# Second attention of a four-layer graph network: the kept ones of eight listed values are marked by replacement and compared, in place of counting equal values by scans

## The chip, the cores and the metric

The kernel runs on one core of one Trainium2 chip. The time is the device time of one execution in microseconds (us), as a median over runs. Engines are named TensorE (PE, with its weight loads PEld), VectorE (DVE), ScalarE (ACT), GpSimd (POOL) and SyncE (SP, which issues the transfers here).

## The reference: what is computed

Four graph layers run one after the other on N = 1354 nodes with 256 features, each on the normalized output of the one before. Layer 1 is the one concerned. It runs two steps (s = 0 and 1), and each builds an attention matrix by nucleus selection: of each row of the softmax only the largest probabilities are kept, so many that their sum reaches 0.9.

```python
def _adj_from_feats(Xa, W1, W2, W3):
    logits = (Xa @ W1) @ W2 @ (Xa @ W3).T
    idx = argsort(-logits, axis=1)                    # equal logits keep their order
    csum = cumsum(softmax(sorted logits), axis=1)
    k_i = sum(csum < 0.9, axis=1) + 1                 # so many of each row are kept
    ...
    return softmax(where(keep, logits, -inf), axis=1)

for s in range(2):
    A = _adj_from_feats(Xa, W1, W2, W3)
    ...
    Xa = A @ Xa
```

Two nodes whose rows of Xa are equal have equal columns of logits. After the first step that happens: where one probability of a row is above 0.9, that row of A keeps a single entry, and the row of A @ Xa is a copy of one row of Xa.

## The kernel before

The 1354 rows are cut into T = 11 tiles of 128 partitions (74 in the last). For each step of layer 1, TensorE makes the logits of a tile, VectorE takes their maximum, and ScalarE writes exp(logit - max) into `rows_b` (all 11 tiles stay in SBUF as 128x1354 fp32) with the row sums in `total`. The target mass of a row is `goal` = 0.9 `total`.

**Search.** `search(s)` narrows an interval of values (`low`, `low` times a ratio) by halving its logarithm FAST[s] times (7 for s = 0, 10 for s = 1). In each halving the mass above a candidate is summed over every row, VectorE taking the tiles below MINE[s], ScalarE the rest (`share_pass`, L1019). `threshold` then sums the mass at or below the upper end of the interval for each tile (L1481) and takes the eight largest values there with MAX8 (L1484) into `top8`. It adds them up from the top (`sum8`, on top of `above`, the mass over the interval), finds the value at which the goal is reached (`cut`), the mass of listed values over it (`listed`) and how many values equal to `cut` are to be kept (`quota`). If eight don't reach the goal, `cut` is the eighth.

**Ties, second attention.** The row may hold more values equal to `cut` than are to be kept. When `threshold` is done, ScalarE writes for each tile the sign of cut - value (`side`, L1175) and its square (`unequal`, L1178) as fp16; VectorE runs a scan along each row that counts the equal ones so far (`count_equals`, L1537). `flags_of_counts` sets a flag if, with all equal values of the row counted, a row still doesn't reach its goal; TensorE transposes the flag column to one row (`any_row`, L729), VectorE reduces it (`any_flag`, L1584), loads it as an integer and branches on it. On the branch `search_on` finishes the halving to SEARCH = 24 steps. `drop_ties` (L1543) moves the equal values beyond the quota to the dropped side, and `keep` (L1660) zeroes what is dropped and sums the rest. This is done in two parts, tiles 0 to 6 and tiles 7 to 10 (`KNOWN_TILES`), so that the scans of the second part stand behind the seventh `keep`.

**Attention.** For each kept tile t, TensorE transposes it in 11 pieces (L710), ScalarE copies these out of PSUM (`take_pT`, L1086 to L1093), and TensorE multiplies them by the values (`product`, L702), one tile behind. TensorE's order is fixed: transposes(t), product(t - 1). ScalarE's is fixed as well: `take_pT`(t), then the output of product(t - 1), and after tile 6 the first `norm_std`, which waits for VectorE's `norm_var` of the first four tiles. VectorE reaches that `norm_var` when it has run all eleven `keep`. SyncE's queue, in order, waits for `keep`(t), loads a tile of the bias of layer 2 over slot_a (L465), waits for transposes(t - 1) and brings back parts of layer 2's weights (L460). Layer 2 then begins with the head projections (L794).

Of the kernel before, what the change touches and what calls it, by code (L numbers as in the profile page):

```python
# [21 lines left out]
P = 128  # L22
T = -(-N // P)
# [14 lines left out]
SEARCH = 24  # L38
FAST = (7, 10)
# [26 lines left out]
def graph_layers(nc, x_in, adj, t_gate, W0, W1, W2, W3, U1, U2, U3, gamma, beta, Wq, Wk, Wv, Wout,  # L66
                 W_sa, a_sa, W_g, b_g, Wa, ba, Wb, bb, out):
    ctx = ExitStack()
    with ctx:
# [42 lines left out]
        unequal = spare  # L112
        ranks = slot_a[:, :].bitcast(fp16).rearrange("p (t s n) -> p t s n", t=T, s=2)
        side, equal_sums = ranks[:, :, 0, :], ranks[:, :, 1, :]
        unequal_on = slot_u[:, N:N + N // 2].bitcast(fp16)
        search_home = (junk, slot_u[:, 0:N])
        side_0, equal_sums_0 = spare[:, 2, :], slot_r[:, 0:N // 2].bitcast(fp16)
# [126 lines left out]
        def vw_rows(part, j):  # L244
# [47 lines left out]
            [sem(f"{n}_{i}") for i in ("step0", "step1_first", "step1_second")] for n in ("halve_on", "cut_on", "tied"))  # L292
        s_listed, s_side, s_counted = sem("cut_listed"), sem("side_of_cut"), sem("equals_counted")
# [50 lines left out]
        KNOWN_TILES = (range(0, 7), range(7, T))  # L344
        FLAG_BANK = {1: 2, 2: 5}
# [237 lines left out]
        def _(pe):  # L583
# [110 lines left out]
            def attention_step(s, rhs):  # L694
# [11 lines left out]
                for t in range(T):  # L706
# [7 lines left out]
                    if s and t == KNOWN_TILES[0][-1]:  # L714
                        pe.wait_ge(s_pt_act, T + t)
                        any_row(2)
# [4 lines left out]
            def any_row(n):  # L721

                pe.wait_ge(s_flags, n + 1)
                if n == 0:
                    for part in range(2):
                        last = nc.tensor.transpose(bank(0)[0:1, part * P:(part + 1) * P], flags[:, part:part + 1],
                                                   ident[:, :])
                else:
                    last = nc.tensor.transpose(bank(FLAG_BANK[n])[0:1, 3 * P:4 * P], flags[:, 0:1], ident[:, :])  # L729
                last.then_inc(s_flags_tr, 1)  # L730
# [184 lines left out]
        def _(act):  # L915
# [354 lines left out]
        def _(dve):  # L1270
# [178 lines left out]
            def halve_on(s, tiles, done):  # L1449

                cols = slice(tiles[0], tiles[-1] + 1)
                home = search_home[s]
                per = len(tiles) + 5
                with dve.Fori(0, SEARCH - FAST[s]) as i:
# [5 lines left out]
                    for k, t in enumerate(tiles):  # L1460
# [3 lines left out]
                            out=home[0:r, :], in0=rows_b[0:r, t, :], scalar=cand[0:r, t:t + 1], in1=rows_b[0:r, t, :],  # L1464
# [10 lines left out]
            def threshold(then, tiles, homes):  # L1475

                for t in tiles:
# [8 lines left out]
                cols = slice(tiles[0], tiles[-1] + 1)  # L1486
                wide = [P, len(tiles), 8]
                above_, total_, mass_, listed_, good_, goal_, quota_, cut_, cand_, cut_inv_ = (
                    table_[:, cols] for table_ in (above, total, mass, listed, good, goal, quota, cut, cand, cut_inv))
                sum8_, top8_ = sum8[:, cols, :], top8[:, cols, :]  # L1490
                then(nc.vector.tensor_tensor(above_, total_, mass_, ALU.subtract))
                then(nc.vector.tensor_tensor_scan(sum8_.rearrange("p t s -> p (t s)"),
                                                  not_first[:, cols, :].rearrange("p t s -> p (t s)"),
                                                  top8_.rearrange("p t s -> p (t s)"), 0.0, ALU.mult, ALU.add))
                then(nc.vector.tensor_tensor(sum8_, sum8_, above_.unsqueeze(2).broadcast_to(wide), ALU.add))
                then(nc.vector.tensor_copy(reach[:, cols], sum8_[:, :, 7]))
                then(nc.vector.tensor_tensor(sum8_, sum8_, goal_.unsqueeze(2).broadcast_to(wide), ALU.is_ge))
                then(nc.vector.tensor_tensor(sum8_, sum8_, top8_, ALU.mult))
                then(nc.vector.reduce_max(cut_, sum8_, AX_X))
                then(nc.vector.tensor_tensor(cut_, cut_, top8_[:, :, 7], ALU.max))  # L1500

                then(nc.vector.tensor_tensor(sum8_, top8_, cut_.unsqueeze(2).broadcast_to(wide), ALU.is_gt))
                then(nc.vector.tensor_tensor(sum8_, sum8_, top8_, ALU.mult))
                then(nc.vector.reduce_sum(good_, sum8_, AX_X))
                then(nc.vector.tensor_tensor(listed_, above_, good_, ALU.add))
                then(nc.vector.tensor_tensor(quota_, goal_, listed_, ALU.subtract))
                then(nc.vector.tensor_tensor(quota_, quota_, cut_, ALU.add))
                then(nc.vector.reciprocal(cut_inv_, cut_))
                then(nc.vector.tensor_tensor(quota_, quota_, cut_inv_, ALU.mult))
                then(nc.vector.scalar_tensor_tensor(out=good_, in0=quota_, scalar=1.0, in1=cand_,  # L1510
# [422 lines left out]
```

## Time and profile before

| what | value |
|---|---|
| median of 3 runs | 1737.13 us (1735.78 to 1737.19) |
| profiled execution, its own time | 1738.17 us |
| its span in the profile | 1736.4 us |
| busy: PE, DVE, ACT, POOL | 86%, 65%, 46%, 7% |
| granted TensorE clock, mean | 0.936 |

Busy shares are means over stages with different limits. The rows further below are from the one profiled execution; start times count from the start of its span.

### The profile page before, as it was taken

The page shows a single profiled execution, that of the slowest core. Times are in us where ns is not written, and L with a number is a line of the kernel's source. Part 1 is how long each engine was busy: PE and PEld are TensorE (multiplying, and loading weights), DVE is VectorE, ACT ScalarE, POOL GpSimd, SP SyncE. Part 2 cuts the span into 40 slices and gives each one's busy share as a digit, 9 for nine tenths or more (in the row PEclk, how much of TensorE's full clock was granted, in tenths as well). Part 3 has the DMA queues.
Part 4 walks back from the last instruction along what each step waited for, and adds up shares of the span by engine and source line. Part 5 has one row for each costly group of instructions (what it writes and reads, how often), then busy time and mean ns, then how long its engine had stood idle before and what let it go on. Part 6 is the DMA issues. An engine that isn't in the chain of part 4 may idle for free.

```text
span 1736.4 us, 25026 instructions
## 1 busy us (share of the span) xinstructions
PE 1496.4 (86%) x10173; PEld 1158.0 (67%) x10173; DVE 1126.3 (65%) x1954; ACT 802.9 (46%) x1237; POOL 124.0 (7%) x124
## 2 busy tenths in 40 slices
PE   6998696999940038899999999999999999999998
PEld 6843485864730037767968778687786867867877
DVE  6758898526999999656465564655646556565662
ACT  5746641347888072444444443434434343444220
POOL 6810010010100002000000000000000000000001
PEclk9998898999975559899999999999999999999999
DMA  9620000520010025025154251543515436196000
GB/s 326 224 76 1 0 1 35 176 81 1 0 32 0 0 103 201 19 49 109 29 107 78 57 101 29 107 78 57 105 30 107 71 65 104 32 203 151 0 7 26
DMA packets 275693, 129.31 MB, mean 74 GB/s; under 512 B 249550, under 2 KB 261312, under 8 KB 275580
## 3 DMA queue, kind: packets, MB, share of 16 engines
q1 hardware_dynamic: 275580, 127.73, 31.4%
q8 instruction: 80, 1.31, 0.3%
q14 instruction: 33, 0.27, 0.1%
HBM read 42.69 MB, written 23.73 MB: 38 GB/s over the span
## 4 chain that ended last, share of the span: by engine, by line
PE 69%; DVE 12%; ACT 9%; issue 7%; DMA 2%; SPq 1%; DVEq 0%; POOLq 0%; POOL 0%; ACTq 0%
PE psum L794 29%; PE psum L860 17%; PE psum L602 9%; ACT psum L1019 6%; PE psum L702 5%; PE psum L608 4%; DVE slot_p L1481 2%; DVE small L1484 2%; PE psum L677 2%; PE psum L710 1%; DVE slot_a L1537 1%; DMA slot_b<-in_adj 1%; PE psum L662 1%; DVE slot_p L1425 1%; PE psum L750 1%
## 5 line engine op out<-in xcount | busy, mean ns | idle before, releaser
L860 PE MATMUL psum<-slot_h,slot_p 128*128 128x256 f16 (+2 forms) x2904 | 330.5, 272 | 1.2 <-DMA slot_p<-slot_r 0.8
L794 PE MATMUL psum<-slot_k,slot_v 128*128 128x512 f16 (+2 forms) x1584 | 318.0, 355 | 12.8 <-DVE slot_b L1787 6.9
L860 PEld LDWEIGHTS psum<-slot_h,slot_p 128*128 128x128 f16 (+2 forms) x2904 | 286.1, 99 | 36.0 <-DVE slot_x L1796 1.0
L794 PEld LDWEIGHTS psum<-slot_k,slot_v 128*128 128x128 f16 (+1 forms) x1584 | 156.9, 100 | 156.3 <-DVE slot_b L1787 8.3
L1208 ACT ACTIVATE psum<-psum,small 128x1354 f32<-128x1354 f32 (+1 forms) x88 | 120.1, 1365 | 271.5 <-DVE small L1772 271.5
L1425 DVE SCALAR_TENSOR_TENSOR slot_p<-slot_b,small 128x1354 f32<-128x1354 f32 x126 | 201.1, 1661 | 2.7 <-DVE small L1416 2.5
L1019 ACT ACTIVATE psum<-slot_b,small 128x1354 f32<-128x1354 f32 (+1 forms) x122 | 168.4, 1380 | 38.7 <-DVEq L1420 38.7
L794 PE MATMUL psum<-slot_t,slot_b 128*128 128x170 f16 x2304 | 176.5, 238 | 2.5 <-DVE slot_t L1740 2.5
L794 PEld LDWEIGHTS psum<-slot_t,slot_b 128*128 128x128 f16 x2304 | 173.9, 98 | 3.2 <-DVE slot_t L1740 2.8
L1768 DVE CUSTOM_DVE_ANT_0 psum<-psum,slot_a 128x1354 f32<-128x1354 f32 (+1 forms) x88 | 138.3, 1571 | 37.1 <-PE psum L794 37.0
L729 PE MATMUL psum<-ident,small 128*1 128x128 f32 x2 | 0.6, 323 | 132.9 <-DVE small L1522 132.9
L1787 DVE TENSOR_TENSOR slot_r<-psum,slot_r 128x1354 f16<-128x1354 f32 (+1 forms) x44 | 69.0, 1569 | 40.2 <-ACT slot_r L1217 40.2
L1787 DVE TENSOR_TENSOR slot_b<-psum,slot_b 128x1354 f16<-128x1354 f32 (+1 forms) x44 | 69.0, 1569 | 40.0 <-ACT slot_b L1217 40.0
L729 PEld LDWEIGHTS psum<-ident,small 128*1 128x1 f32 x2 | 0.2, 82 | 133.3 <-DVE small L1522 133.3
L579 POOL TENSOR_TENSOR slot_x<-slot_x,slot_p 128x256 f32<-128x256 f32 (+1 forms) x11 | 8.0, 726 | 1011.7 <-ACT slot_p L1266 1011.7
L1779 DVE RECIPROCAL small<-small 128x1 f32<-128x1 f32 (+1 forms) x88 | 14.3, 163 | 91.5 <-ACT psum L1208 91.5
L1754 DVE SCALAR_TENSOR_TENSOR slot_v<-psum,slot_v 128x340 f16<-128x340 f32 x64 | 32.8, 513 | 49.8 <-ACT slot_v L1197 49.8
L750 PE MATMUL psum<-slot_a,slot_h 128*128 128x512 f32 (+2 forms) x132 | 58.0, 589 | 7.9 <-ACT slot_t L1061 7.9
L794 PE MATMUL psum<-slot_w,slot_u 128*128 128x256 f16 (+1 forms) x528 | 61.5, 272 | 1.2 <-DVE slot_u L1754 1.2
L702 PE MATMUL psum<-slot_v,slot_p 128*128 128x256 f32 (+3 forms) x242 | 57.2, 395 | 5.4 <-ACT slot_p L1093 5.4
L1754 DVE SCALAR_TENSOR_TENSOR slot_k<-psum,slot_k 128x340 f16<-128x340 f32 x64 | 32.8, 513 | 43.8 <-ACT slot_k L1197 43.8
L572 POOL TENSOR_TENSOR slot_x<-slot_x,slot_r 128x256 f32<-128x256 f32 (+1 forms) x33 | 30.7, 929 | 401.7 <-ACT slot_r L1039 401.7
(228 smaller groups left out, 2345.8 us busy)
## 6 DMA issues: line engine op xcount, KB each, us to landing
slot_a<-bias SPq DMA_DIRECT2D x10, 677.0 KB
slot_b<-adj_transposed SPq DMA_DIRECT2D x10, 677.0 KB, 4.8
slot_b<-weight_parts SPq DMA_DIRECT2D x12, 512.0 KB, 4.7
slot_b<-in_adj SPq DMA_DIRECT2D x2, 2708.0 KB, 13.5
bias<-slot_u SPq DMA_DIRECT2D x8, 677.0 KB, 5.8
adj_transposed<-slot_a SPq DMA_DIRECT2D x2, 2560.0 KB
weight_parts<-slot_k SPq DMA_DIRECT2D x12, 256.0 KB, 2.7
weight_parts<-slot_r SPq DMA_DIRECT2D x12, 256.0 KB, 2.2
```

The costliest lines, as they stand in the source:

```text
L602: last = nc.tensor.matmul(dst, lhs[0:ROWS[k], k, t * P:t * P + ROWS[t]], rhs[0:ROWS[k], k, :], start=(k == 0), stop=(k == T - 1))
L608: last = nc.tensor.matmul(dst, lhs[:, kd, t * P:t * P + ROWS[t]], w[:, kd, :], start=(kd == 0), stop=(kd == KD - 1))
L702: last = nc.tensor.matmul(dst, pT[0:ROWS[k], t % 2, k, 0:ROWS[t]], rhs[0:ROWS[k], k, :], start=(k == 0), stop=(k == T - 1))
L750: return nc.tensor.matmul(dst, h[0:ROWS[k], k, kd * P:(kd + 1) * P], adjT[0:ROWS[k], k, c0:c0 + cw], start=(k == 0), stop=(k == T - 1))
L794: last = nc.tensor.matmul(dst, lhs(pl), rhs(pr), start=(first and n == 0 and m == 0), stop=(final and n == len(pieces) - 1 and m == len(PA ...
L860: last = nc.tensor.matmul(dst, pT2[n % 2][0:ROWS[k], part, k, 0:ROWS[i]], vw[0:ROWS[k], other, k, :], start=(part == HI and k == 0 and oth ...
L1019: nc.scalar.activation(psum[0:r, 3 * m * BANK:3 * m * BANK + N], rows_b[0:r, t, :], func, bias=cand[0:r, t:t + 1], scale=-1.0, accum_out=s ...
L1208: nc.scalar.activation(logits_of(n, r), logits_of(n, r), ACT.Exp, bias=neg_top[0:r, t:t + 1], scale=2.0, accum_out=total[0:r, t:t + 1]).th ...
L1425: nc.vector.scalar_tensor_tensor(out=(junk, junk_a)[t % 2][0:r, :], in0=rows_b[0:r, t, :], scalar=cand[0:r, t:t + 1], in1=rows_b[0:r, t, : ...
L1754: nc.vector.scalar_tensor_tensor(out=unit_cols(LO, a, u), in0=unit_psum(a, u), scalar=UNSCALE[unit_of(a, u)[0]], in1=unit_cols(HI, a, u), ...
L1768: nc.vector.tensor_tensor_reduce(out=logits_of(n, r), in0=logits_of(n, r), in1=bias[0:r, t, :], scale=1.0, scalar=-3.0e38, op0=ALU.add, op ...
L1787: nc.vector.tensor_tensor(att16[n % 2][0:r, LO, 0:N], logits_of(n, r), att16[n % 2][0:r, HI, 0:N], ALU.subtract).then_inc(s_att_lo, 1)
```

## The change

The first attention does the same operations as before, from functions that are cut differently (`threshold` becomes `list_eight` and `cut_of_list`). In the second attention, `side`, `unequal` and the scans go, and with them ScalarE's two passes over each tile, `drop_ties`, the second flag and the cut and quota arithmetic. In their place `known_from_needles` makes three things out of the list of eight. The flag is set if the eight listed values don't reach the goal in some row. The needles (`sum8`) are the listed values that are to be kept, the others zero. For each tile, `mark_kept` writes a copy of the row in which the first value equal to each needle is replaced by 1e30 (`match_replace`), into one of two buffers in slot_u, and `keep` keeps what in that copy is above `cand`, the upper end of the interval. If the flag is set, `search_on(1)` finishes the halving over all eleven tiles, lists eight values again, and `thin_rows(1)` finds the kept ones with sides, a scan and a quota as the first attention's branch does.

```diff
-            act.wait_ge(s_listed, 1)
-            for t in range(T):
-                r = ROWS[t]
-                if t >= 4:
-                    act.wait_ge(s_counted, t - 3)
-                nc.scalar.activation(side[0:r, t, :], rows_b[0:r, t, :], ACT.Sign, bias=cut[0:r, t:t + 1],
-                                     scale=-1.0).then_inc(s_side, 1)
-                act.wait_ge(s_side, 2 * t + 1)
-                nc.scalar.activation(unequal[0:r, t % 4, :], side[0:r, t, :], ACT.Square).then_inc(s_side, 1)
             attention(1)
...
+            def sums_of_list(then):
+
+                then(nc.vector.tensor_tensor(above, total, mass, ALU.subtract))
+                then(nc.vector.tensor_tensor_scan(sum8.rearrange("p t s -> p (t s)"),
+                                                  not_first.rearrange("p t s -> p (t s)"),
+                                                  top8.rearrange("p t s -> p (t s)"), 0.0, ALU.mult, ALU.add))
+                then(nc.vector.tensor_tensor(sum8, sum8, above.unsqueeze(2).broadcast_to(wide), ALU.add))
...
+            def needles_of_list(then):
+
+                then(nc.vector.tensor_tensor(sum8, sum8, top8, ALU.subtract))
+                then(nc.vector.tensor_tensor(sum8, sum8, goal.unsqueeze(2).broadcast_to(wide), ALU.is_lt))
+                then(nc.vector.tensor_tensor(sum8, sum8, top8, ALU.mult))
+
+            def mark_kept(t):
+
+                r = ROWS[t]
+                nc.vector.match_replace(out=marked[t % 2][0:r, :], in_to_replace=sum8[0:r, t, :],
+                                        in_values=rows_b[0:r, t, :], imm_value=MARK).then_inc(s_mark, 1)
...
+            def search_on(s):
+
+                halve_on(s, range(T), s_halve_on[s])
+                then = chain_of(s_cut_on[s])
+                then(nc.vector.tensor_scalar(cand, low, float(np.exp(SPAN / 2.0 ** SEARCH) * (1 + 2e-6)), None, ALU.mult))
+                list_eight(then, range(T), (junk,))
+                cut_of_list(then)
+
+            def thin_rows(s, then):
+
+                side, unequal, equal_sums = tie_homes[s]
+                for t in range(T):
+                    r = ROWS[t]
+                    sides_here(t, side, unequal, then)
+                    count_equals(t, equal_sums, unequal, then)
+                    drop_ties(t, side, equal_sums, then)
+                    then(nc.vector.scalar_tensor_tensor(
+                        out=rows_b[0:r, t, :], in0=side[0:r, :], scalar=0.0, in1=rows_b[0:r, t, :],
+                        op0=ALU.is_le, op1=ALU.mult))
...
+            def known_from_needles():
+
+                then = chain_of(s_cut_of[1])
+                sums_of_list(then)
+                then(nc.vector.tensor_scalar(equals, goal, 1 - 1e-6, None, ALU.mult))
+                flag(0, sum8[:, :, 7], equals, ALU.is_lt).then_inc(s_flags, 1)
+                needles_of_list(then)
+                dve.wait_ge(s_flags_tr, 2)
+                mark_kept(0)
+                lower = any_flag(bank(0, P, 1), link)
                 with dve.If(lower > 0):
+                    search_on(1)
+                    then = chain_of(s_tied[1])
+                    thin_rows(1, then)
+                    then(nc.vector.memset(cand, -1.0))
...
                 def keep(t):
                     r = ROWS[t]
-                    if s and t not in (tiles[0] for tiles in KNOWN_TILES):
-                        drop_ties(t, side[:, t, :], equal_sums[:, t, :], link)
                     if s:
+                        dve.wait_ge(s_mark, t + 1)
                         nc.vector.scalar_tensor_tensor(
-                            out=rows_b[0:r, t, :], in0=side[0:r, t, :], scalar=0.0, in1=rows_b[0:r, t, :],
-                            op0=ALU.is_le, op1=ALU.mult, accum_out=kept[0:r, t:t + 1]).then_inc(s_a_rows, 1)
+                            out=rows_b[0:r, t, :], in0=marked[t % 2][0:r, :], scalar=cand[0:r, t:t + 1],
+                            in1=rows_b[0:r, t, :], op0=ALU.is_gt, op1=ALU.mult,
+                            accum_out=kept[0:r, t:t + 1]).then_inc(s_a_rows, 1)
...
                 if s:
-                    for n, tiles in enumerate(KNOWN_TILES):
-                        known_from_counts(n)
-                        for t in tiles:
-                            keep(t)
+                    for t in range(T):
+                        if t:
+                            mark_kept(t)
+                        keep(t)
```

## Rows read from the trace of the kernel before

**Rows 1.** The page: span, and shares of the chain that ended last.
```profile
span 1736.4 us, 25026 instructions
PE 69%; DVE 12%; ACT 9%; issue 7%; DMA 2%; SPq 1%; DVEq 0%; POOLq 0%; POOL 0%; ACTq 0%
```

**Rows 2.** Chain in order of time (start us, us, what), 560 to 735 us.
```profile
...
608.79 20.21 DVE slot_a L1537 x7
...
633.57 1.59 DVE slot_b L1660 x2
...
689.26 7.31 PE psum L702 x22
...
697.77 4.75 PE psum L702 x22
...
722.34 12.68 PE psum L794 x133
```

**Rows 3.** Timelines of TensorE and ScalarE; in brackets idle before, and who ended it.
```profile
671.75 4.92 PE L702 MATMUL psum<-slot_v,slot_p 128*128 128x256 f32 x22
...
677.71 4.92 PE L702 MATMUL psum<-slot_v,slot_p 128*128 128x256 f32 x22
...
689.26 7.31 PE L702 MATMUL psum<-slot_v,slot_p 128*128 128x256 f32 x22 [5.43 <-ACT slot_p L1093]
...
687.60 0.21 ACT L921 ACTIVATE small<-small 128x4 f32<-128x4 f32 x1 [10.42 <-DVE small L1286]
```

**Rows 4.** Timeline of VectorE: end of a halving, the list of eight, the cut.
```profile
551.57 0.17 DVE L1446 TENSOR_TENSOR small<-small 128x11 f32<-128x11 f32 x1
552.28 0.17 DVE L1416 TENSOR_TENSOR small<-small 128x11 f32<-128x11 f32 x1 [0.54 <-DVE small L1446]
...
565.35 1.63 DVE L1481 SCALAR_TENSOR_TENSOR slot_p<-slot_b,small 128x1354 f32<-128x1354 f32 x1
...
567.02 1.57 DVE L1484 MAX8 small<-slot_p 128x8 f32<-128x1354 f32 x1
...
601.43 0.17 DVE L1491 TENSOR_TENSOR small<-small 128x11 f32<-128x11 f32 x1
...
602.30 0.18 DVE L1496 COPY small<-small 128x11 f32<-128x11 f32 x1
602.51 0.25 DVE L1497 TENSOR_TENSOR small<-small 128x88 f32<-128x88 f32 x1
...
605.70 0.17 DVE L1512 TENSOR_TENSOR small<-small 128x11 f32<-128x11 f32 x1
```

**Rows 5.** Timeline of VectorE: the second part's flag, then the first part's branch.
```profile
669.58 0.17 DVE L1568 TENSOR_SCALAR small<-small 128x4 f32<-128x4 f32 x1
...
670.26 1.62 DVE L1543 SCALAR_TENSOR_TENSOR slot_a<-slot_a,small 128x1354 f16<-128x1354 f16 x1
...
631.84 0.28 DVE L1584 TENSOR_REDUCE small<-psum 1x1 f32<-1x128 f32 x1
...
635.33 1.61 DVE L1543 SCALAR_TENSOR_TENSOR slot_a<-slot_a,small 128x1354 f16<-128x1354 f16 x1
...
638.74 1.61 DVE L1543 SCALAR_TENSOR_TENSOR slot_a<-slot_a,small 128x1354 f16<-128x1354 f16 x1
```

**Rows 6.** VectorE's groups by line and shape: busy us, mean ns of one, idle before.
```profile
L1537 DVE TENSOR_TENSOR_SCAN slot_a<-small,slot_k 128x1354 f16<-128x1354 f32 x10 | 29.4, 3008 | 2.9 <-ACT slot_k L1178 2.9
...
L1664 DVE SCALAR_TENSOR_TENSOR slot_b<-slot_b,small 128x1354 f32<-128x1354 f32 x10 | 16.2, 1623 | 3.9 <-issue 3.9
...
L1877 DVE TENSOR_SCALAR slot_k<-slot_r,small 128x1354 f32<-128x1354 f32 x10 | 9.2, 918 | 0.1
...
L1334 DVE TENSOR_TENSOR slot_k<-slot_k,slot_b 74x1354 f32<-74x1354 f32 x1 | 1.6, 1567 | 0.0
```

**Rows 7.** By window: PE, PEld, DVE, ACT, POOL busy, PEclk, DMA share, GB/s.
```profile
640.00:646.00 6.00, 6.00 (x26) 5.23 (x25) 5.72 (x9) 1.51 (x4) 0.00 (x0) 0.77 0.97 354
```

**Rows 8.** SyncE's queue: the last piece of layer 2's weights is issued.
```profile
697.80 0.33 SPq L460 DMA_DIRECT2D slot_b<-weight_parts  x1
```

More of the change, by code:

```diff
@@ L111, in graph_layers @@
         spare = slot_k[:, 0:2 * N].bitcast(fp16).rearrange("p (i n) -> p i n", i=4)
-        unequal = spare
         ranks = slot_a[:, :].bitcast(fp16).rearrange("p (t s n) -> p t s n", t=T, s=2)
[L114 to L117, printed above, removed]
+        marked = [slot_u[:, i * N:(i + 1) * N] for i in range(2)]
+        tie_homes = ((spare[:, 2, :], spare[:, 0, :], slot_r[:, 0:N // 2].bitcast(fp16)),
+                     (ranks[:, 0, 0, :], ranks[:, 1, 0, :], ranks[:, 0, 1, :]))
         u1 = slot_u[:, 0:4 * D].rearrange("p (k s d) -> p k s d", k=KD, s=STEPS)
@@ L728, in any_row @@
                 else:
-                    last = nc.tensor.transpose(bank(FLAG_BANK[n])[0:1, 3 * P:4 * P], flags[:, 0:1], ident[:, :])
+                    last = nc.tensor.transpose(bank(0)[0:1, 0:P], flags[:, 0:1], ident[:, :])
                 last.then_inc(s_flags_tr, 1)
@@ L1473, in halve_on, with list_eight @@
                     dve.wait_ge(done, base + (n + 3))
-            def threshold(then, tiles, homes):
+            def list_eight(then, tiles, homes):
                 for t in tiles:
@@ L1484, in threshold @@
                     then(nc.vector.max(top8[0:r, t, :], part[0:r, :]))
[L1486 to L1510, printed above, removed]
-                                                    op0=ALU.is_lt, op1=ALU.mult))
-                then(nc.vector.tensor_tensor(cut_, cut_, good_, ALU.max))
@@ L1514, in flag @@
-            def flag(part, held, limit, op, tiles=range(T)):
-                link(nc.vector.memset(good, 0.0))
-                c0, c1 = tiles[0], min(tiles[-1] + 1, TL)
-                last = nc.vector.tensor_tensor(good[:, c0:c1], held[:, c0:c1], limit[:, c0:c1], op)
-                if tiles[-1] == TL:
-                    last = nc.vector.tensor_tensor(good[0:RL, TL:T], held[0:RL, TL:T], limit[0:RL, TL:T], op)
-                link(last)
+            def sums_of_list(then):
[4 more added lines that the diff above has]
+                then(nc.vector.tensor_tensor(sum8, sum8, above.unsqueeze(2).broadcast_to(wide), ALU.add))
@@ L1522, in flag @@
+            def flag(part, held, limit, op):
+                link(nc.vector.memset(good, 0.0))
+                nc.vector.tensor_tensor(good[:, 0:TL], held[:, 0:TL], limit[:, 0:TL], op)
+                link(nc.vector.tensor_tensor(good[0:RL, TL:T], held[0:RL, TL:T], limit[0:RL, TL:T], op))
                 return nc.vector.reduce_max(flags[:, part:part + 1], good, AX_X)
@@ L1555, in sides_here @@
                 then(nc.vector.tensor_tensor(unequal_to[0:r, :], side_to[0:r, :], side_to[0:r, :], ALU.mult))
-            def flags_of_counts(tiles):
-                c0, c1 = tiles[0], min(tiles[-1] + 1, TL)
-                cols = slice(c0, tiles[-1] + 1)
-                equal_count = equal_sums[:, :, N - 1]
-                link(nc.vector.memset(reach, 0.0))
-                last = nc.vector.tensor_tensor(reach[:, c0:c1], equal_count[:, c0:c1], cut[:, c0:c1], ALU.mult)
-                if tiles[-1] == TL:
-                    last = nc.vector.tensor_tensor(reach[0:RL, TL:T], equal_count[0:RL, TL:T], cut[0:RL, TL:T], ALU.mult)
-                link(last)
-                link(nc.vector.tensor_tensor(reach[:, cols], reach[:, cols], listed[:, cols], ALU.add))
-                link(nc.vector.tensor_scalar(equals[:, cols], goal[:, cols], 1 - 1e-6, None, ALU.mult))
-                flag(0, reach, equals, ALU.is_lt, tiles).then_inc(s_flags, 1)
             def chain_of(done):
@@ L1632, in known_from_counts @@
[L1632 to L1651 removed]
+                        search_on(0)
```

76 lines of the change are left out of this document (28 added, 48 removed).

## The prediction

> **What bounds the kernel now.** I read the page first: TensorE is most of the chain that ended last, VectorE 12% of it [rows 1]. So a change to VectorE's work counts only where VectorE is on that chain, and I went to the chain in order of time around the second attention [rows 2]. It shows four things. From the end of the cut at 605.87 (605.70 and 0.17 [rows 4]) to the first kept tile there is no TensorE work at all: ScalarE's sign and square keep the first scan waiting for 2.9 us [rows 6], to 608.79, seven scans take 20.2 us, and the flag and the branch bring `keep`(0) to 633.57 [rows 2]. Then TensorE sets the pace. Product(5) starts at 671.75 and product(6) at 677.71, with the transposes of a tile between them: 5.96 us a tile [rows 3], while VectorE needs 3.41 us a tile (635.33 to 638.74 [rows 5]). Then there is a hole: product(7) starts at 689.26 after 5.43 us of idle TensorE, because ScalarE sat 10.42 us in front of `norm_std`, waiting for a `norm_var` that VectorE reached only behind the second part's scans and keeps [rows 3]. Last, layer 2 starts at 722.34 [rows 2]. From there on the engines' orders are what they were, so whatever moves 722.34 moves the end by as much.
>
> **The path without the branch.** From the end of the list (601.43 [rows 4]) the new chain is: three operations of `sums_of_list` to 602.30 (as now, [rows 4]); the limit and the flag, 0.68 us by the same run of instructions in rows 5 (669.58 to 670.26), to 602.98; three needle operations on 88 columns, 0.28 us each with the wait (0.25 in rows 4), to 603.84. TensorE's transpose of the flag runs beside these. Then `mark_kept`(0). The trace has no replacement. The nearest row is MAX8, also one pass against eight values, 1.57 us [rows 4]; the other bound is the scan, 3.0 us [rows 6]. I take 1.57 plus 0.13 for bringing in eight needles: 605.54. The flag's reduction to the next large operation took 1.73 us (631.84 [rows 5] to 633.57 [rows 2]), so `keep`(0) starts at 607.3 against 633.57: 26.3 us earlier.
>
> A `keep` now reads fp32 as the listing pass does (1.63 us [rows 4], against 1.59 [rows 2]), so marking plus keeping is about 3.5 us a tile. `keep`(1), on which product(0) hangs, is thus 26.1 us earlier, not 26.3. From there 3.5 us is under TensorE's 5.96 and hides behind it; it would show only from 4.2 us a mark on.
>
> The hole goes too. VectorE is through with all keeps near 607.3 + 11 x 3.5 = 646, while ScalarE reaches `norm_std` after product(5), at about 651. So product(7) follows at TensorE's pace. Product(8) would start at 689.63 in the old trace's time (677.71 and two paces [rows 3]) instead of 697.77 [rows 2]: 8.1 us, of which 5.4 are the idle time and the rest is product(7)'s slow start, 7.31 against 4.75 us [rows 2]. Sum: 26.1 + 8.1 = 34.2 us earlier at layer 2's start.
>
> What this uncovers: bias and weights now have to arrive 34 us earlier. Their issues wait for keeps and for transposes, which move by the same 26 to 34 us; the queue's last weight piece went out at 697.80 [rows 8], 24.5 us ahead of layer 2, and keeps that lead. One tile's bias and weight piece are about 1.2 MB in 5.96 us, some 200 GB/s, and in a window where more was asked the queues moved 354 [rows 7]. I cost this at nothing; without that lead, one piece late would cost its own few us. ScalarE's 22 removed passes, beyond the first pair, ran beside the scans and are worth nothing by themselves.
>
> **Whether the branch is taken.** This decides all. Before, the flag asks whether the goal is missed with *all* values of the row equal to the cut counted. After, it asks whether *eight* listed values miss it. These differ where more than eight equal values straddle the goal. I worked the reference's inputs through the same search in double precision. After step 0, 1312 nodes have a row of Xa of their own, and the others fall into groups of equal rows; one group has eleven members, all copies of one value row. In the second attention each of them is a column with the same probability. In rows 315, 436, 789, 846 and 1227 these eleven equal values stand at the cut, and the mass down to the eighth listed value is 0.99955, 0.99905, 0.99905, 0.98530 and 0.99990 of the goal; the limit is 1 - 1e-6. So five rows of 1354 set the new flag. The old rule, with eleven equals counted, sets it for none, which agrees with the trace: behind 631.84 comes `keep`, not a halving. The smallest shortfall, 1e-4, is a hundred times the limit and the largest is 1.5%, so rounding doesn't undo it. One flagged row sends all eleven tiles through the branch.
>
> **Cost of the branch**, all on VectorE, TensorE waiting:
> - `halve_on`: SEARCH - FAST[1] = 14 rounds. A round is a loop turn of 0.53 us (551.75 to 552.28, [rows 4]), two small operations and three at the end, 0.20 each with their waits, and eleven passes, each awaited. An awaited pass in the list goes from 565.35 to 567.02, 1.67 us [rows 4]. 0.53 + 1.0 + 18.4 = 19.9; times 14 = 279 us. Bounds: 1.55 a pass (the 1.63 less the overlap of its accumulator read) gives 262, 0.1 more for waits counted in a register gives 294.
> - the list again: 601.43 - 565.35 = 36.1 us; the cut again, 4.4 us (601.43 to 605.87) [rows 4].
> - `thin_rows`, per tile: two comparisons (1.62 [rows 6] and 0.03 of wait, 3.3), two tensor-tensor operations on fp16 alone, one scan (3.0), `drop_ties` (1.65), the final mask (1.6). For the fp16 pair the bounds are 1.57 us (the same operation in fp32) and 0.92 (1354 elements in a row where the engine passes more than one a cycle) [rows 6]; one shares the operation, the other is faster as half-size operands may be, and I take the middle, 1.25. Together 3.3 + 2.5 + 3.0 + 1.65 + 1.6 = 12.1; times 11 = 133 us, from 126 to 140.
> - `cand`, `memset`, entry into the branch: about 1 us. No trace shows code that is fetched only when it is jumped to; up to 10 us.
>
> Sum 279 + 36 + 4.4 + 133 + 1 = 453 us. On the fp16 pair the Trainium skill ("VectorE: DVE Perf Modes", section "The perf-mode tier table") says that `tensor_tensor` on 16-bit operands in SBUF runs at twice the rate of fp32. By that rule each is about half of the 1.57 us of rows 6, estimated 0.8 to 0.9, and the branch would be some 9 us shorter than by the middle; no row of this case shows it. The sum above doesn't use it.
>
> **The total.** The profiled execution took 1738.2 us by its own clock, 1.1 above the median of the runs. 1738.2 - 34.2 + 453 = 2157.0, so 2156 as a median.
>
> **Rivals.**
> - *The branch isn't taken* (ends faster). Place: the integer branch ahead of `keep`(0); decided when no row's listed mass is below the goal by 1e-6. For it speaks that before, two branches of this kind were passed over. Against it, the five rows. It would need equal columns to be no ties at the cut in the chip's arithmetic, but near-equal ones would give the same shortfall. Time 1737.1 - 34.2 = 1703.
> - *The replacement runs a pass per needle*: 8 x 1.57 = 12.6 us a mark, 14.4 us a tile with its keep, above 5.96. `keep`(10) then ends some 157 us behind the branch and the norms of all four groups stand behind it, so layer 2 starts about 113 us later than in the forecast: 2270 us. Nothing in the trace tells a mark's price. The Trainium skill ("Vector Engine (DVE) Microarchitecture Reference", section "The match/index hardware and the swap-based sort pattern") has all eight needles compared in one streamed pass, which speaks against this rival; the trace can't show it.
> - *The hole stays*, for instance because another wait of ScalarE's norms lies under it: 8 us less gain, 2164. It is inside the range.
>
> **Chances and range.** Branch taken with a mark near one pass 0.89; branch taken with dear marks 0.03; branch not taken 0.08. About 0.2% (3.5 us) is what a measurement can tell from no change. Slower 0.92, faster 0.07, within 0.2% 0.01 (a dear mark that eats the 34 us without the branch). Range of the likeliest: halving -17 to +15, thinning -7 to +7, fetch 0 to +10, hole +8. They won't all fall on one side: 2128 to 2190.
>
> **What would show it.** In the profile after: on VectorE, 14 x 11 passes of `halve_on` and eleven scans behind the flag's branch, some 450 us with TensorE idle; `keep`(0) near 1060 instead of 633.57; a mark near 1.6 to 1.7 us; no 5.4 us idle ahead of product(7); from `keep`(0) to layer 2's start 81 us instead of 89. If no halving passes stand there, the step on the flag is wrong, and the time is near 1703.

## The result, and the profile after

The changed kernel takes 2146.67 us (median of four runs, 2145.84 to 2148.57) against 1737.16 for the kernel before in the same rounds: a ratio of 1.236, interval 1.2342 to 1.2378. That is 409.5 us slower where 419 had been forecast, and inside the range. The branch is taken, and nearly all of its work is where the prediction put it; the profiled execution (2145.84 us by its own clock, span 2144.1) shows it at once.

First the page of the changed kernel: the span, the busy time, the TensorE clock in 40 slices and the chain by engine.

```profile
span 2144.1 us, 25724 instructions
...
PE 1492.2 (70%) x10172; PEld 1153.8 (54%) x10172; DVE 1515.6 (71%) x2437; ACT 772.0 (36%) x1215; POOL 119.5 (6%) x124
...
PE   7987979992000000000398999999999999999999
...
PEclk9998989996555555555699999999999999999999
...
PE 57%; DVE 17%; issue 16%; ACT 7%; DMA 1%; DVEq 0%; SPq 0%; POOLq 0%; POOL 0%; ACTq 0%
```

TensorE is no busier than before in microseconds, and its share falls from 86% to 70% because the span has grown. The gap is visible in the slices: nine zeros in a row, where the granted clock is 0.5 as well. "issue" stands at 16% on the chain. Most of it is not idle time: the chain in order of time shows pieces of 1.50 us of it inside the halving passes of 1.63. These passes are waited for by a count held in a register, and the profile names no releaser for them. A share of the chain tells where to look, not what is going on.

The windows put numbers to the gap. Columns: the window, its length, then busy time (and instructions) of PE, PEld, DVE, ACT and POOL, the granted clock, the DMA share and GB/s.

```profile
606.00:1050.00 444.00, 0.00 (x0) 0.00 (x0) 426.61 (x507) 0.00 (x0) 0.00 (x0) 0.50 0.00 0
1050.00:1131.00 81.00, 71.53 (x388) 62.70 (x389) 62.85 (x150) 31.24 (x81) 9.45 (x11) 0.92 0.51 173
1131.00:2144.00 1013.00, 987.82 (x7925) 778.66 (x7923) 567.66 (x1057) 403.25 (x571) 7.98 (x11) 0.99 0.39 73
```

For 444 us VectorE alone works. What follows is the second attention's products, and the last window, 1013 us, is layer 2 to the end; before it was 1014 (1736.4 - 722.34 [rows 2]). So everything happened ahead of layer 2, as forecast.

VectorE's timeline of the changed kernel, from the first mark to `keep`(1), shows each part of the branch. Columns: start, duration, engine, line, operation, and in brackets the idle time before it.

```profile
603.20 0.09 DVE L1510 MATCH_VALUE_LOAD slot_u<-small,slot_b 128x8 f32 x1
603.27 1.55 DVE L1510 MATCH_REPLACE8 slot_u<-small,slot_b 128x1354 f32<-128x1354 f32 x1
604.75 0.27 DVE L1566 TENSOR_REDUCE small<-psum 1x1 f32<-1x128 f32 x1
...
606.15 0.15 DVE L1440 COPY small<-small 128x1 f32 x1 [0.96 <-DVE small L1567]
...
606.61 1.63 DVE L1447 SCALAR_TENSOR_TENSOR slot_p<-slot_b,small 128x1354 f32<-128x1354 f32 x1
...
626.03 0.15 DVE L1440 COPY small<-small 128x1 f32 x1 [0.45 <-DVE small L1456]
...
884.17 1.63 DVE L1465 SCALAR_TENSOR_TENSOR slot_p<-slot_b,small 128x1354 f32<-128x1354 f32 x1
...
920.24 0.17 DVE L1472 TENSOR_TENSOR small<-small 128x11 f32<-128x11 f32 x1
...
924.72 3.29 DVE L1547 SCALAR_TENSOR_TENSOR slot_a<-slot_b,small 128x1354 f16<-128x1354 f32 x2
928.05 0.87 DVE L1550 TENSOR_TENSOR slot_a<-slot_a 128x1354 f16<-128x1354 f16 x1
928.95 0.86 DVE L1551 TENSOR_TENSOR slot_a<-slot_a 128x1354 f16<-128x1354 f16 x1
929.85 2.98 DVE L1533 TENSOR_TENSOR_SCAN slot_a<-small,slot_a 128x1354 f16<-128x1354 f32 x1
...
936.13 1.63 DVE L1547 SCALAR_TENSOR_TENSOR slot_a<-slot_b,small 128x1354 f16<-128x1354 f32 x1
...
1050.55 1.63 DVE L1641 SCALAR_TENSOR_TENSOR slot_b<-slot_u,small,slot_b 128x1354 f32<-128x1354 f32 x1 [0.23 <-DVE small L1633]
...
1052.36 1.55 DVE L1510 MATCH_REPLACE8 slot_u<-small,slot_b 128x1354 f32<-128x1354 f32 x1
1053.95 1.63 DVE L1641 SCALAR_TENSOR_TENSOR slot_b<-slot_u,small,slot_b 128x1354 f32<-128x1354 f32 x1
```

A mark is one pass of 1.55 us, the needle load in front of it takes 0.09. The branch costs 0.96 us to enter. A round of the halving starts at 606.15 and the next at 626.03: 19.88 us, as 19.9 had been forecast. The list starts at 884.17, the cut at 920.24, the thinning at 924.72 and its second tile at 936.13, so a tile is 11.41 us. `keep`(0) starts at 1050.55.

TensorE's timeline of the same kernel starts with the end of the gap and then shows product(7), product(8) and the start of layer 2:

```profile
1052.24 2.61 PE L707 MATMUL psum<-ident,slot_b 128*128 128x128 f32 x11 [449.38 <-DVE slot_b L1641]
...
1058.04 5.14 PE L699 MATMUL psum<-slot_v,slot_p 128*128 128x256 f32 x22
...
1099.96 4.92 PE L699 MATMUL psum<-slot_v,slot_p 128*128 128x256 f32 x22
...
1105.92 4.92 PE L699 MATMUL psum<-slot_v,slot_p 128*128 128x256 f32 x22
...
1130.64 0.61 PE L788 MATMUL psum<-slot_t,slot_b 128*128 128x170 f16 x3 [2.46 <-DVE slot_t L1721]
```

The hole ahead of product(7) [rows 3] is gone, product(7) takes 4.92 us instead of 7.31 [rows 2], and from `keep`(0) to layer 2 it is 80.1 us (1130.64 - 1050.55) instead of 88.8.

### The profile page after: what moved, and what is told of

It is laid out like the page before. It is cut to its first block, busy times and chain, and to the rows that moved or that the text cites. A ratio compares the mean times of both kernels' runs of the same rounds, so it can differ in the third digit from the quotient of the medians.

```text
span 2144.1 us, 25724 instructions
## 1 busy us (share of the span) xinstructions
PE 1492.2 (70%) x10172; PEld 1153.8 (54%) x10172; DVE 1515.6 (71%) x2437; ACT 772.0 (36%) x1215; POOL 119.5 (6%) x124
## 4 chain that ended last, share of the span: by engine, by line
PE 57%; DVE 17%; issue 16%; ACT 7%; DMA 1%; DVEq 0%; SPq 0%; POOLq 0%; POOL 0%; ACTq 0%
PE psum L788 23%; PE psum L854 15%; PE psum L599 7%; ACT psum L1013 5%; PE psum L699 4%; PE psum L605 3%; DVE slot_p L1465 3%; DVE small L1468 2%; DVE slot_a L1547 2%; DVE slot_a L1533 2%; PE psum L674 1%; PE psum L707 1%; DVE slot_p L1447 1%; DMA slot_b<-in_adj 1%; PE psum L659 1%
## 5 line engine op out<-in xcount | busy, mean ns | idle before, releaser
L707 PE MATMUL psum<-ident,slot_b 128*128 128x128 f32 (+3 forms) x242 | 33.8, 296 | 456.3 <-DVE slot_b L1641 450.2
L707 PEld LDWEIGHTS psum<-ident,slot_b 128*128 128x128 f32 (+3 forms) x242 | 30.3, 154 | 459.4 <-DVE slot_b L1641 450.9
L1447 DVE SCALAR_TENSOR_TENSOR slot_p<-slot_b,small 128x1354 f32<-128x1354 f32 (+1 forms) x154 | 250.9, 1629 | 5.5
L1080 ACT ACTIVATE slot_p<-psum 128x512 f32<-128x512 f32 (+1 forms) x22 | 12.7, 575 | 516.6 <-PE psum L707 516.5
L569 POOL TENSOR_TENSOR slot_x<-slot_x,slot_r 128x256 f32<-128x256 f32 (+1 forms) x33 | 25.7, 780 | 815.0 <-ACT slot_r L1033 815.0
```

Of the source, the lines that this page charges most:

```text
L707: last = nc.tensor.transpose(bank(3 * (t % 2) + b)[0:ROWS[k], i * P:i * P + ROWS[t]], rows_b[0:ROWS[t], t, k * P:k * P + ROWS[k]], ident[0 ...
L1447: nc.vector.scalar_tensor_tensor(out=junk[0:r, :], in0=rows_b[0:r, t, :], scalar=cand[0:r, t:t + 1], in1=rows_b[0:r, t, :], op0=ALU.is_gt, ...
```

## The experiments

Two questions had to be settled. The first is whether the branch is the whole loss, and whether its price is made up as forecast. The second is where the hole came from: the prediction says from late scans and keeps alone; its rival, that another wait of ScalarE's norms lies under it. Some kernels leave part of the computation out. The first keeps only the eight listed values where five rows need one to three more, as do the fourth and the seventh, which are built on it. The second takes its cut from a search that was not finished.

**1. The flag never set.**

```diff
-                then(nc.vector.tensor_scalar(equals, goal, 1 - 1e-6, None, ALU.mult))
+                then(nc.vector.tensor_scalar(equals, goal, 0.5, None, ALU.mult))
```

> The changed kernel with the flag's limit at half the goal, so that the branch is never taken; the five rows whose eleven equal values straddle the goal then keep eight of them, so their attention weights lack one to three entries. Theory (the branch is data's doing, and the rest of the change gains): keep(0) starts near 606.5 us (the flag's reduction at 604.75 in the changed kernel's trace, plus 1.73), layer 2 near 687 to 688, no idle ahead of product(7); time 1702 to 1704. The difference to the changed kernel, 444 us, is then the branch. Rival (the gain in front of the branch is lost again, for instance in a wait of the norms or in transfers that come late): keep(0) at 606.5 all the same but layer 2 later than 690, time 1706 to 1737.

1703.79 us, ratio 0.9804 (0.9789 to 0.9819). This is the rival in which the branch isn't taken, which had been put at 1703. The branch alone is worth 2146.67 - 1703.79 = 442.9 us, and without it the change gains 33.4 us. VectorE's end of the list and `keep`(0), then TensorE's product(0), product(7) and layer 2, in this kernel:

```profile
600.01 0.17 DVE L1472 TENSOR_TENSOR small<-small 128x11 f32<-128x11 f32 x1
...
605.66 1.63 DVE L1641 SCALAR_TENSOR_TENSOR slot_b<-slot_u,small,slot_b 128x1354 f32<-128x1354 f32 x1 [1.26 <-issue]
```

```profile
613.16 6.75 PE L699 MATMUL psum<-slot_v,slot_p 128*128 128x256 f32 x22
...
656.68 4.92 PE L699 MATMUL psum<-slot_v,slot_p 128*128 128x256 f32 x22
...
687.37 12.79 PE L788 MATMUL psum<-slot_t,slot_b 128*128 128x170 f16 x142 [2.46 <-DVE slot_t L1721]
```

No idle time stands ahead of product(7). The 1.26 us of "issue" ahead of `keep`(0) is a branch that is passed over: load of an integer, comparison, jump.

**2. The branch without its search.** Only the cut and the thinning stay in it.

```diff
-                    search_on(1)
+                    cut_of_list(chain_of(s_cut_on[1]))
```

> The changed kernel whose branch makes the cut from the list at hand and thins, without the 14 halvings and without a second list. Theory (each part of the branch costs its own sum, nothing beside it): 278.2 us of halvings and 36.1 of list go, the cut (4.5) and the thinning (125.5) stay, so 2146.7 - 314.5 = 1832 us. The halvings don't part equal values, so the cut is the same. Rival (the branch also has a fixed price, fetching code or a later clock): 5 us or more above 1832.

1832.87 us, ratio 1.0546 (1.053 to 1.0563). The difference to the changed kernel is 313.8 us, which the trace after splits into 278.0 for the halving (606.15 to 884.17) and 36.1 for the list: 314.1. VectorE goes straight from the flag to the cut, and 130 us later to `keep`(0):

```profile
606.56 0.17 DVE L1472 TENSOR_TENSOR small<-small 128x11 f32<-128x11 f32 x1 [0.77 <-DVE small L1567]
...
736.88 1.63 DVE L1641 SCALAR_TENSOR_TENSOR slot_b<-slot_u,small,slot_b 128x1354 f32<-128x1354 f32 x1 [0.24 <-DVE small L1633]
```

So the parts add up, and none of this work is hidden by anything else. The rival, a fixed price of 5 us or more for entering the branch, is out.

**3. The hole in the kernel before, its wait one tile later.** If ScalarE's early wait for `norm_var` is all that makes the hole, moving the first `norm_std` behind one more tile gives the 8 us back.

```diff
-                    elif t == 6:
+                    elif t == 7:
                         norm_std(GROUPS[0])
```

> The kernel before with one line moved: ScalarE's first norm_std comes after the seventh product's output instead of the sixth's. Theory (the 5.43 us hole ahead of product(7) is ScalarE's wait for norm_var, and the hole also costs product(7) its slow start): pT of tile 7 is then copied before the wait, product(7) starts near 683.7, layer 2 8 us earlier, 1729 us. Rival (TensorE is held there by the keeps or the scans themselves): no change, 1737.

1734.65 us, ratio 0.9986 (0.9977 to 0.9996): 2.5 us, not 8. The eleven executions lie between 1731.1 and 1737.7, so the gain is small beside their spread; in the trace, which is that of the median, layer 2 starts at 720.21, 2.1 us earlier. ScalarE's and TensorE's timelines of this kernel:

```profile
687.71 0.21 ACT L921 ACTIVATE small<-small 128x4 f32<-128x4 f32 x1 [4.88 <-DVE small L1286]
...
693.74 0.20 ACT L921 ACTIVATE small<-small 128x4 f32<-128x4 f32 x1 [4.06 <-DVE small L1286]
```

```profile
683.36 4.92 PE L702 MATMUL psum<-slot_v,slot_p 128*128 128x256 f32 x22
...
697.91 12.74 PE L702 MATMUL psum<-slot_v,slot_p 128*128 128x256 f32 x44 [2.81 <-ACT slot_p L1093]
```

Product(7) now follows without a gap, at 683.36, so the named wait did make the old hole. But ScalarE still waits 4.88 us for the late `norm_var`, and then 4.06 us in front of its second `norm_std`, whose `norm_var` follows on VectorE. The copies for product(9) stand behind that, and the hole comes back there: the rival has its share. The last two products take 12.74 us instead of 9.71, because the granted clock stays at 0.50 (1.2 GHz) for the 6 us behind the gap.

**4. Two marks a tile.** On the kernel of experiment 1, each replacement is done twice, which makes mark and keep 5.0 us a tile. By the prediction 5.96 of TensorE covers that all but for `keep`(1).

```diff
                 r = ROWS[t]
+                for _ in range(1):
+                    link(nc.vector.match_replace(out=marked[t % 2][0:r, :], in_to_replace=sum8[0:r, t, :],
+                                                 in_values=rows_b[0:r, t, :], imm_value=MARK))
                 nc.vector.match_replace(out=marked[t % 2][0:r, :], in_to_replace=sum8[0:r, t, :],
...
```

> As the run with the flag that is never set, but every tile is marked twice, 1.63 us more a tile. Theory (from the second tile on VectorE's 3.4 us a tile hide behind TensorE's 5.96, so 5.05 us hide as well): only the marks of tiles 0 and 1 show, layer 2 3.3 us later, time 3.3 us above that run. Rival (VectorE's time a tile is on the path after all): 11 x 1.63 = 18 us above.

1713.54 us, ratio 0.9863 (0.9848 to 0.9878): 9.8 us more than experiment 1, three times what was expected. The hole is back, with ScalarE's wait and TensorE's in the timelines:

```profile
662.82 0.20 ACT L915 ACTIVATE small<-small 128x4 f32<-128x4 f32 x1 [8.57 <-DVE small L1271]
```

```profile
664.48 6.71 PE L699 MATMUL psum<-slot_v,slot_p 128*128 128x256 f32 x22 [3.58 <-ACT slot_p L1087]
...
696.96 3.30 PE L788 MATMUL psum<-slot_t,slot_b 128*128 128x170 f16 x22 [2.46 <-DVE slot_t L1724]
```

The keeps are over at 660.78 instead of 641.49, and ScalarE stands in front of `norm_std` from 654.3 on. Product(6) is 4.1 us later than in experiment 1 (654.78 against 650.73), product(7) 7.8 (664.48 against 656.68), product(8) 9.6 (672.22 against 662.64): 4.1 for the late start, 3.7 for the wait, 1.8 for product(7)'s slow start, at a clock of 0.75 in its 6.7 us. So a keep that hides behind TensorE's pace is not yet hidden: `norm_var` stands behind the *last* keep in VectorE's order, and ScalarE asks for it after six products.

**5. The kernel before with both waits of the norms moved.**

```diff
-                    elif t == 6:
+                    elif t == 7:
                         norm_std(GROUPS[0])
...
-                    elif t == 8:
+                    elif t == 9:
                         norm_std(GROUPS[0])
                         norm_rows(GROUPS[0])
-                    elif t == 9:
                         norm_std(GROUPS[1])
```

> The kernel before with both of ScalarE's early norm waits moved: the first norm_std behind product(6)'s output, the second with its rows, and the next group's, behind product(8)'s. With the first wait alone moved, the trace showed the hole again two tiles later (2.81 us ahead of product(9), and products 9 and 10 in 12.7 us instead of 9.7), behind the second norm_std and norm_rows. Theory (ScalarE's order of waits makes the hole, wherever it stands): no idle of TensorE above 0.8 us between products 1 and 10, layer 2 near 714.5 instead of 722.3, time 1729. Rival (VectorE's late keeps hold the tail by themselves, since all norms stand behind them): layer 2 not before 719, time 1734 as with one wait moved.

1732.99 us, ratio 0.9969 (0.9957 to 0.9981): 4.2 us. The six executions lie between 1728.3 and 1733.7, and the trace is of the slowest. The products now run through, as expected, and the last ends at 704.6 (694.85 + 9.71), 8.2 us ahead of before (712.8). But from there it is 12.9 us to layer 2 instead of 9.6. ScalarE, VectorE and TensorE:

```profile
694.72 0.20 ACT L921 ACTIVATE small<-small 128x4 f32<-128x4 f32 x1
```

```profile
694.95 0.18 DVE L1293 RECIPROCAL small<-small 128x4 f32<-128x4 f32 x1 [1.32 <-ACT small L921]
```

```profile
694.85 9.71 PE L702 MATMUL psum<-slot_v,slot_p 128*128 128x256 f32 x44
...
713.67 1.36 PE L591 MATMUL psum<-ident,slot_h 128*128 128x128 f32 x6 [6.16 <-ACT slot_h L928]
...
717.48 22.99 PE L794 MATMUL psum<-slot_t,slot_b 128*128 128x170 f16 x288 [2.45 <-DVE slot_t L1739]
```

The edit itself does that. ScalarE's second `norm_std` and its rows now stand behind the output of product(8), where they stood behind that of product(7), and VectorE, which started the norms at 685.60, is idle 1.32 us in front of that `norm_std` at 694.72. From it to layer 2 it is 22.8 us, and TensorE's last transposes wait 6.16 us for ScalarE's rows, where they waited 3.99 before. So 3.3 us of the 8.2 are lost behind the last product.

**6. The same with a smaller first part.** To bring the keeps forward, six tiles instead of seven are scanned ahead of the flag.

```diff
-        KNOWN_TILES = (range(0, 7), range(7, T))
-        FLAG_BANK = {1: 2, 2: 5}
+        KNOWN_TILES = (range(0, 6), range(6, T))
+        FLAG_BANK = {1: 5, 2: 2}
```

> As the last one, and the first part has six tiles instead of seven, so that six scans stand ahead of keep(0). Theory: 2.9 us less, since TensorE reaches tile 6 at about 667.8 and the second part's five scans have let keep(6) through by 668: time 1726. Rival: the 2.9 us come back as a hole ahead of tile 6 or in the norms, 1729.

1749.36 us, ratio 1.0071 (1.0055 to 1.0086), worse than before. ScalarE and TensorE:

```profile
651.70 1.42 ACT L1174 ACTIVATE slot_a<-slot_b,small 74x1354 f16<-74x1354 f32 x1 [19.63 <-DVE slot_a L1536]
```

```profile
655.94 7.95 PE L702 MATMUL psum<-slot_v,slot_p 128*128 128x256 f32 x22 [18.37 <-ACT slot_p L1093]
```

Neither expectation, 1726 or 1729, held. ScalarE takes tile 10's sign only when the seventh scan has freed one of its four buffers. That scan now stands behind six keeps, where with seven tiles it stood ahead of them all, and ScalarE's copies for the products stand behind the sign. TensorE is idle for 18.37 us ahead of product(0).

**7. Two marks, norms moved as in 5.** The kernel of experiment 4 (the flag never set, each replacement twice) with the edit of experiment 5: VectorE's keeps are as late, but ScalarE asks for the norms later.

> The run with two marks a tile and the flag never set, with ScalarE's norm waits moved as above. Two marks alone cost 9.8 us, of which the trace shows 1.9 at keep(0), 1.7 at keep(1), and then 3.58 us idle and a slow start ahead of product(7), behind norm_std. Theory (the second mark's per-tile time is hidden and only the norms' wait shows): the latter go, 1703.8 + 3.6 = 1707 us. Rival (they stay): 1713.

1709.73 us, ratio 0.9844 (0.9829 to 0.9859): 3.8 us better than with two marks alone, 5.9 worse than with one mark, and between the 1707 and 1713 expected. TensorE:

```profile
671.64 9.71 PE L699 MATMUL psum<-slot_v,slot_p 128*128 128x256 f32 x44
...
694.27 5.93 PE L788 MATMUL psum<-slot_t,slot_b 128*128 128x170 f16 x59 [2.46 <-DVE slot_t L1723]
```

The products end at 681.35 without a gap, so the hole and its slow start are gone, as the theory had it. But layer 2 starts 12.9 us later, as in experiment 5, not 9.6. Counted from the end of the list (601.18 here, 600.01 in experiment 1), product(0) starts 4.0 us later than with one mark and takes 1.6 less (5.14 for 6.75), and the way from the last product to layer 2 is 3.3 longer: 5.7 of the 5.9 us.

**8. A second list of eight instead of the search.** Each tile has a flag of its own, and a tile with a flagged row takes the next eight values from its marked copy. The norms are moved as in 5. The search for rows that sixteen values don't satisfy is left out; none of the five needs it, as each lacks one to three values.

```diff
+                lower = dve.value_load(missed[0:1, t:t + 1], min_val=0, max_val=P)
+                with dve.If(lower > 0):
...
+                    then(nc.vector.scalar_tensor_tensor(
+                        out=again[0:r, :], in0=home, scalar=cand[0:r, t:t + 1], in1=home, op0=ALU.is_le, op1=ALU.mult))
+                    then(nc.vector.max(next8[0:r, :], again[0:r, :]))
...
+                    then(nc.vector.match_replace(out=home, in_to_replace=need8[0:r, :], in_values=home, imm_value=MARK))
```

> The changed kernel with a branch for each tile in place of the one for all: TensorE sums the flags of each tile, VectorE loads one integer a tile, and only where it isn't zero it takes the eight largest that aren't marked yet, adds them up from where the first eight ended, and marks what is still needed, sixteen in all; ScalarE's norm waits are moved as above. What is left out is the halving for rows that sixteen values don't satisfy. Theory (rows 315, 436, 789, 846 and 1227 lie in tiles 2, 3, 6 and 9): four second lists of about 5.6 us each, eleven loads and branches of about 1.3 us; keep(0) near 606.5, keep(10) near 678, layer 2 near 700 to 707, time 1715 to 1722. Rival (branches cost more than 1.3 us, or the second list isn't hidden at all): above 1730. Rival (other tiles are flagged too): more than four second lists in the trace.

1712.61 us, ratio 0.9862 (0.9847 to 0.9877): faster than both kernels, and 8.8 us above experiment 1, which takes no second list and has the norms where they were. VectorE in tiles 1 and 2:

```profile
606.62 1.55 DVE L1513 MATCH_REPLACE8 slot_u<-small,slot_b 128x1354 f32<-128x1354 f32 x1
608.21 1.63 DVE L1664 SCALAR_TENSOR_TENSOR slot_b<-slot_u,small,slot_b 128x1354 f32<-128x1354 f32 x1
...
611.61 1.63 DVE L1645 SCALAR_TENSOR_TENSOR slot_k<-slot_u,small 128x1354 f32<-128x1354 f32 x1
...
617.48 1.63 DVE L1664 SCALAR_TENSOR_TENSOR slot_b<-slot_u,small,slot_b 128x1354 f32<-128x1354 f32 x1 [0.24 <-DVE slot_u L1656]
```

Second lists stand at 611.61, 620.88, 636.96 and 653.03: tiles 2, 3, 6 and 9. Those are the tiles of rows 315, 436, 789 with 846, and 1227, so the chip flags just the tiles of the rows that the prediction had worked out. Each list costs some 5.9 us (611.61 to 617.48), and the keeps end at 664.71 instead of 641.49. ScalarE and TensorE:

```profile
666.74 0.20 ACT L919 ACTIVATE small<-small 128x4 f32<-128x4 f32 x1 [7.78 <-DVE small L1274]
```

```profile
668.40 5.02 PE L703 MATMUL psum<-slot_v,slot_p 128*128 128x256 f32 x22 [2.79 <-ACT slot_p L1091]
```

A hole of 2.79 us stands ahead of product(8), behind the same wait for `norm_var`. The last product ends at 683.67, and layer 2 starts at 696.59, again 12.9 us later. About 3.3 of the 8.8 us are thus, as an estimate, the price of the moved norms and not of the second lists.

## Why the prediction came out as it did

**Whether the branch is taken: right.** This step decided the sign. Eleven equal columns straddle the goal in five rows, and the flag now asks about eight values, not about the cut. The trace after shows the halving, experiment 8 the four tiles. That it is equal values which set the flag there rests on the calculation; the traces show the tiles.

**The price of the branch: 453 forecast.** Taken as the prediction took it, from the flag's reduction plus the 1.73 us that a passed-over branch takes (606.48) to `keep`(0) (1050.55), it is 444.1. The halving took 278 for 279, the list 36.1 and the cut 4.5 for 4.4; what had been put at 1 us for the entry comes to nothing by this count. Most of the miss is in one term, the fp16 pair in `thin_rows`: the two `tensor_tensor` operations take 0.87 and 0.86 us where the middle of the bounds, 1.25, had been taken. That is below even the lower bound, 0.92. With its waits the pair takes 1.80 us (928.05 to 929.85) for 2.5, which over eleven tiles is 7.7 of the 9.3 us by which the total was too high (2156 for 2146.67). One more of VectorE's groups in the kernel after (busy us, mean ns, idle us) tells what the gain hangs on:

```profile
L1539 DVE SCALAR_TENSOR_TENSOR slot_a<-slot_a,small 128x1354 f16<-128x1354 f16 x10 | 16.3, 1630 | 0.4
```

Half precision alone doesn't do it: `scalar_tensor_tensor` at L1539 reads and writes fp16 too and takes the 1.63 us of fp32. The Trainium skill ("VectorE: DVE Perf Modes", section "The perf-mode tier table") gives `tensor_tensor` on 16-bit operands twice the fp32 rate; the trace comes near it, 0.87 against 1.57 [rows 6], a factor of 1.8. The prediction's estimate by that rule, 9 us less, comes to 2147. Two bounds don't add up as written: 1.55 us a pass gives 260 us of halving, not 262, and the ends of the four terms add up to 2132 at the lower side, where the range goes down to 2128. Neither decides anything here.

**The mark: right.** 1.55 us and a load that overlaps the operation before it; mark and keep together 3.40 us a tile for 3.5. The rival with a pass for each needle is out. The Trainium skill ("Vector Engine (DVE) Microarchitecture Reference", section "The match/index hardware and the swap-based sort pattern") has eight needles compared in one streamed pass, and the trace agrees with its 1.55 us.

**The gain without the branch: 34.2 forecast, 33.4 measured** (experiment 1). `keep`(0) comes at 605.66, 1.6 us earlier than worked out, but 1.4 of that is no doing of the change: in that trace the list already ends at 600.01 instead of 601.43 [rows 4]. Counted from there `keep`(0) stands at 5.65 us for 5.87, and layer 2 at 87.4 against 120.9 before, 33.6 us less. What lacks against the forecast is in a term that the prediction didn't have: product(0), at a low clock in its first part, takes 6.75 us there and 5.77 before. Layer 2 to the end takes 1015.6 us there and 1014.1 before, and no run tells why.

**The hole: right for this change, wrong in its threshold.** Product(8) follows product(5) after 17.9 us (1105.92 - 1088.05). Before it was 25.9, as TensorE's timeline has product(8) at 697.61; the prediction took the chain's 697.77 [rows 2]. So the hole was worth 8.0 us, where 8.1 had been forecast. From `keep`(0) the forecast had 81 us to layer 2, and it is 80.1. But "it would show only from 4.2 us a mark on" failed: at 3.1 us a mark, 9.8 us showed (experiment 4) where 3.3 was expected. The step looked at TensorE's pace alone. What counts as well is when the last keep is over, since `norm_var` stands behind it on VectorE and ScalarE asks for it after six products. Where ScalarE asks one tile later (experiment 7), the second mark makes no hole.

**What the runs make of the hole.** With the hole closed, the way from the last product to layer 2 counts, and it has two lengths:

| kernel | norms start | last product ends | layer 2 | from the last product |
|---|---|---|---|---|
| after | 1086.44 | 1121.09 | 1130.64 | 9.6 |
| flag never set | 641.49 | 677.81 | 687.37 | 9.6 |
| no halving | 773.03 | 807.68 | 817.24 | 9.6 |
| two marks | 660.78 | 687.39 | 696.96 | 9.6 |
| before | 685.57 | 712.78 | 722.34 | 9.6 |
| before, one wait moved | 685.68 | 710.65 | 720.21 | 9.6 |
| before, norms moved | 685.60 | 704.56 | 717.48 | 12.9 |
| six tiles first, norms moved | 700.80 | 721.90 | 734.83 | 12.9 |
| two marks, norms moved | 662.04 | 681.35 | 694.27 | 12.9 |
| second list, norms moved | 664.71 | 683.67 | 696.59 | 12.9 |

Whenever the second `norm_std` is moved behind product(8), 3.3 us are added, wherever VectorE starts the norms; with the first wait alone moved it stays at 9.6. In the last four kernels VectorE is idle for 1.3 to 3.9 us in front of that `norm_std`, and layer 2 starts 22.8 us after it each time; from the norms' start it is 31.9 to 34.0. So late keeps cost time through ScalarE's waits for `norm_var`, which make the hole, and not by a path of their own. Experiment 3 got only 2.5 us of the 8 because the hole came back two products later, experiment 5 only 4.2 because the edit that closed it lengthened the tail. An order of ScalarE that closes the hole and keeps the 9.6 us was not tried, so whether all 8 us could be had in the kernel before stays open.

## What to carry to other kernels

A cheap main path with a costly branch is priced by the data: work out from the inputs whether one row trips it, and under what the new condition counts, before anything is costed; here five rows of 1354 turned a gain of 33 us into a loss of 410. Make the fallback as small as the miss (a flag per tile and a second list of eight cost 8.8 us, without a search behind it for rows that need still more, where the full search cost 443). Moving a wait later also moves what stands behind it: here that took back 3.3 us. And work that hides behind another engine's pace is hidden only if nothing queued behind its *last* instruction is due earlier.

## What the runs showed of the hardware

- A branch that VectorE passes over costs 1.26 us ahead of `keep`(0) (experiment 1). Where VectorE has long operations in front, loading a flag and branching for each tile cost nothing: in experiment 8 `keep`(1) follows its mark at 1.59 us (606.62 to 608.21), as it does without a branch (1052.36 to 1053.95). Code that is jumped to for the first time began 0.96 us behind the flag, so the up to 10 us allowed for its fetch were not needed in this kernel.
- A hole costs more than its length where the clock falls: in the kernel before, the granted clock is 0.68 over product(7) behind 5.43 us of idle time; in experiment 3 it is 0.50 for 6 us behind 2.81 us, which adds 3.0 us to the next two products. In experiment 8 it stays at 1.00 behind 2.79 and 3.09 us. Behind the long gap, and two sets of transposes at 0.50, product(0) takes 5.14 us in the changed kernel, 5.77 before and 6.75 in experiment 1, where the clock is still 0.50 for its first 3.3 us. How long the clock stays down after such a start was not the same from kernel to kernel, and no run here tells why.
